# Fusing the output projection, token mixing and feed-forward of a Perceiver layer into one straight-line program

### What does this kernel compute?

```python
x = x + xattn(layernorm(x), ctx, w_q, w_kv, w_out, b_out)        # softmax(q k^T / 8) v, then @ w_out + b_out
x = x + time_mix(layernorm(x), ...)
x = x + relu(layernorm(x) @ w1 + b1) @ w2 + b2

def time_mix(x, ...):
    shifted = pad(x, one row of zeros ahead)[:, :-1]
    k_in = x * mix_key        + shifted * (1 - mix_key)          # the same for v_in and r_in
    k, v, r = k_in @ Wk.T, v_in @ Wv.T, sigmoid(r_in @ Wr.T)
    td = exp(-exp(time_decay))
    for t: e = exp(time_first + k[t]); wkv[t] = (num + e*v[t]) / (den + e)
           num, den = td*num + exp(k[t])*v[t], td*den + exp(k[t])
    return (r * wkv) @ Wo.T + bo
```

### What does the change do?

The third and fourth program become one, `finish_layer`, with a fixed, hand-unrolled order of steps on each engine. The products of heads (`v`), the sums over heads (`y`), the transposes (`turn`), the mixing products (`mix`), their projection (`mixed_out`) and the feed-forward (`feed_in`, `feed_out`) of different chunks stand between one another. The token mixing is no longer made on VectorE: the weights are multiplied by the mixing shares once, and each product becomes two, with the tokens now and one token before. The sum over heads, and that over hidden blocks, stays in two PSUM banks across the steps, so two slots for attended heads and three for hidden blocks are enough. The scratch `o_scratch` gets another order (`by_pair`), written by the attention program in the same number of stores; one pair of heads then takes 9 products of 512 columns where it took 10, and its low parts one full-height operation where it took one over 64 partitions and twice the width. GpSimd does only the set-up of constants.

```diff
+def by_pair(o_dram):
+    return o_dram.rearrange("b c n -> (b c n)").rearrange("(j c b n) -> j c b n", j=NH // 2, c=DC, b=NB)
...
                 sp.wait_ge(o_done, b * SB + (half + 1) * (SB // 2))
                 w = SB // 2
-                dst = o_dram[bass.ds(b, 1), :, :].rearrange("a (k x) (i n) -> i x (a k) n", x=R, i=G)
+                dst = by_pair(o_dram)
                 for i in range(G):
                     src = o_t[i * R:(i + 1) * R, :, half * w:(half + 1) * w, :].rearrange("p k s x -> p k (s x)")
-                    sp.dma_start(dst[i, :, :, half * w * R:(half + 1) * w * R], src).then_inc(stored[half], 16)
+                    sp.dma_start(dst[2 * i + half, :, bass.ds(b, 1), :].rearrange("(k x) a n -> x k (a n)", x=R), src).then_inc(stored[half], 16)
...
 def attention_output(nc, w_kv, w_out, b_out, x, o_dram, resid):
+    PROJECTION.update(w_kv=w_kv, w_out=w_out, b_out=b_out, x=x, o_dram=o_dram)
+def mix_and_feed(nc, channels, squares, bo, w1, b1_cols, w2, b2, resid, out):
+    finish_layer(nc, channels, squares, bo, w1, b1_cols, w2, b2, resid, out, **PROJECTION)
+def finish_layer(nc, channels, squares, bo, w1, b1_cols, w2, b2, resid, out, w_kv, w_out, b_out, x, o_dram):
...
+    RAW, HIDS = 3, 3
+    LN, REC = 2 * CTT + 5, 7
...
+            def load(n):
+                c, j = divmod(n, HP)
+                if n >= RAW:
+                    sp.wait_ge(o_lo_done, n - RAW + 1)
+                src = by_pair(o_dram)[j, :, c * CB:(c + 1) * CB, :]
+                sp.dma_start(oa[n % RAW], src[0:P]).then_inc(o_in[n % RAW], 16)
+                for r in range(2):
+                    sp.dma_start(ob[n % RAW][r * DCB:(r + 1) * DCB], src[P:DC, :, r * NQ:(r + 1) * NQ]).then_inc(o_in[n % RAW], 16)
...
+            load(0)
+            load(1)
+            sp.dma_start(wo_raw, w_out.rearrange("(j p) n -> p j n", p=P)).then_inc(wo_in, 16)
+            sp.dma_start(channel[:, :, :], channels).then_inc(ch_in, 16)
+            sp.dma_start(b1_col[:, :], b1_cols).then_inc(ch_in, 16)
+            sp.wait_ge(wv_lo_done, 3)
+            load(2)
+            sp.wait_ge(bias_zero, 1)
+            for n, v in enumerate((b_out, bo, b2)):
+                for row in (0, BR - 1):
+                    sp.dma_start(bias_raw[row:row + 1, n, :], v.rearrange("(a n) -> a n", a=1)).then_inc(b_in, 16)
+            load(3)
+            load(4)
+            load(5)
+            for m in range(4):
+                sp.dma_start(square[:, m, :, :], squares[m, :, :].rearrange("(k p) n -> p k n", p=P)).then_inc(sq_in, 16)
+            sp.wait_ge(wo_lo_done, 1)
+            load_x(0)
+            for n in range(6, 12):
+                load(n)
+            load_x(1)
+            for n in range(12, 17):
+                load(n)
+            sp.wait_ge(sq_lo_done, 13)
+            sp.dma_start(w1_raw, w1.rearrange("(k p) n -> p k n", p=P)).then_inc(w1_in, 16)
+            for n in range(17, 27):
+                load(n)
+            sp.wait_ge(w1_lo_done, 1)
+            sp.dma_start(w2_raw, w2.rearrange("(f p) n -> p f n", p=P)).then_inc(w2_in, 16)
+            load(27)
+            sp.wait_ge(w2_lo_done, 1)
+            load_x(2)
+            load(28)
+            load_x(3)
+            for n in range(29, NC * HP):
+                load(n)
+            out_v = out.rearrange("(t b) q d -> (b q) t d", b=P // NQ)
+            for c in range(NC):
+                for half in range(2):
+                    sp.wait_ge(z_added, 2 * c + half + 1)
+                    tiles = slice(c * CTT + 2 * half, c * CTT + 2 * half + 2)
+                    sp.dma_start(out_v[:, tiles, :], resid[:, tiles, :]).then_inc(stored, 16)
+            sp.wait_ge(stored, 2 * NC * 16)
...
+                for dst, by in ((now_hi, channel[:, 2:5, :]), (before_hi, rest[:, :, :])):
+                    for m in range(3):
+                        for k in range(KB):
+                            nc.scalar.activation(dst[:, m, k, :], square[:, m, k, :], ACT.Copy, scale=by[:, m, k:k + 1]).then_inc(sq_hi_done, 1)
+                nc.scalar.activation(mo_hi[:, :, :], square[:, 3, :, :], ACT.Copy).then_inc(sq_hi_done, 1)
...
+            def hi(n):
+                s, r = n % 2, n % RAW
+                act.wait_ge(o_in[r], (n // RAW + 1) * 48)
+                if n >= 2:
+                    act.wait_ge(v_ready, n - 1)
+                nc.scalar.activation(oa_hi[s], oa[r], ACT.Copy)
+                nc.scalar.activation(ob_hi[s], ob[r], ACT.Copy).then_inc(o_hi_done, 1)
...
+            def at(n):
+                act.wait_ge(v_ready, n + 1)
+                if n >= 2:
+                    act.wait_ge(y_done, n - 1)
+                nc.scalar.activation(at_hi[:, n % 2, :], cols[n % 2][:, :], ACT.Copy).then_inc(at_hi_done, 1)
...
+            def relu(n):
+                f, s = n % FB, n % HIDS
+                act.wait_ge(f_ready, n + 1)
+                if n < HIDS:
+                    act.wait_ge(v_ready, NC * HP)
+                else:
+                    act.wait_ge(z_done, n - HIDS + 1)
+                nc.scalar.activation(hid_hi[s], cols[n % 2][:, :], ACT.Relu, bias=b1_col[:, f:f + 1])
+                nc.scalar.activation(hid[s], cols[n % 2][:, :], ACT.Relu, bias=b1_col[:, f:f + 1]).then_inc(hid_done, 1)
...
+                            dve.wait_ge(sq_hi_done, n)
+                            nc.vector.scalar_tensor_tensor(dst[:, m, k, :], square[:, m, k, :], by[:, m, k:k + 1], bits(hi_part[:, m, k, :]),
+                                                           ALU.mult, ALU.subtract).then_inc(sq_lo_done, 1)
...
+            def lo(n):
+                s, r = n % 2, n % RAW
+                dve.wait_ge(o_hi_done, n + 1)
+                nc.vector.tensor_tensor(oa_lo[s], oa[r], bits(oa_hi[s]), ALU.subtract)
+                nc.vector.tensor_tensor(ob_lo[s], ob[r], bits(ob_hi[s]), ALU.subtract).then_inc(o_lo_done, 1)
+            def at(n):
+                dve.wait_ge(at_hi_done, n + 1)
+                nc.vector.tensor_tensor(at_lo[:, n % 2, :], cols[n % 2][:, :], bits(at_hi[:, n % 2, :]), ALU.subtract).then_inc(at_lo_done, 1)
...
-            def mix(c):
-                for k in range(KB):
-                    now, before = xnT[:, k, :, 1:NQ + 1], xnT[:, k, :, 0:NQ]
-                    dve.wait_ge(tp_read[0], c * KB + (k + 1))
-                    nc.vector.tensor_tensor(diff[:, k, :, :], now, before, ALU.subtract).then_inc(diff_done, 1)
-                for k in range(KB):
-                    before = xnT[:, k, :, 0:NQ]
-                    for m in range(3):
-                        if m == 0:
-                            dve.wait_ge(diff_done, c * KB + (k + 1))
-                        if not (fresh(c) and k == 0):
-                            dve.wait_ge(mix_lo, c * NM + (3 * k + m - 2))
-                        nc.vector.scalar_tensor_tensor(mixed[:, m, :, :], diff[:, k, :, :], channel[:, 2 + m, k:k + 1],
-                                                       before, ALU.mult, ALU.add).then_inc(mix_done, 1)
...
-            def values(c, j, first):
-                i = j % DEEP
-                pe.wait_ge(oa_lo_done, c * HP + (j + 1))
-                pe.wait_ge(ob_lo_done, c * HP + (j + 1))
-                if not (first and j < 2):
-                    pe.wait_ge(at_lo_done, c * HP + (j - 1))
+            def v(n):
+                s, j = n % 2, n % HP
+                if n == 0:
+                    pe.wait_ge(wv_lo_done, 3)
+                pe.wait_ge(o_lo_done, n + 1)
+                if n >= 2:
+                    pe.wait_ge(at_lo_done, n - 1)
+                a_hi, a_lo = ([t[s][:, :, r * NQ:(r + 1) * NQ] for r in range(2)] for t in (oa_hi, oa_lo))
+                w_hi, w_lo = ([t[:, j, r:r + 2, :].rearrange("p z d -> p (z d)") for r in range(2)] for t in (wva_hi, wva_lo))
+                terms = [t for r in range(2) for t in ((w_hi[r], a_hi[r]), (w_lo[r], a_hi[r]), (w_hi[r], a_lo[r]))]
+                terms += [(wvb_hi[:, j, :], ob_hi[s]), (wvb_lo[:, j, :], ob_hi[s]), (wvb_hi[:, j, :], ob_lo[s])]
+                for m, (w, o) in enumerate(terms):
+                    last = nc.tensor.matmul(batches(cols[s][:, :]), w, o, start=m == 0, stop=m == len(terms) - 1)
+                last.then_inc(v_ready, 1)
...
+            def y(n):
+                s, c, j = n % 2, n // HP, n % HP
+                for t in range(CTT):
+                    if j == 0:
+                        biased(t, 0)
+                    tok = slice(t * P, (t + 1) * P)
+                    for m, (a, w) in enumerate(((at_hi, wo_hi), (at_hi, wo_lo), (at_lo, wo_hi))):
+                        last = nc.tensor.matmul(sums[t // 2][:, t % 2 * DM:(t % 2 + 1) * DM], a[:, s, tok], w[:, j, :], start=False,
+                                                stop=j == HP - 1 and m == 2, skip_group_check=True)
+                    if j == HP - 1 and t == 1:
+                        last.then_inc(y_half, 1)
+                last.then_inc(y_done, 1)
+            def mix(c, o, m):
```

(212 more changed lines are left out.)

753 lines of the change are left out of this document (255 added, 498 removed).

### Where does the old version spend its time?

One profiled execution on the slowest core, in us unless ns is written; L12 is line 12 of the kernel. 1 busy time (PEld: TensorE's weight loads), 2 busy tenths in 40 slices (PEclk: granted clock), 3 DMA queues, 4 the chain that ended last, 5 costly groups with the idle time before them and its releaser, 6 DMA issues. The chain is left out here.

```text
span 2573.1 us, 43052 instructions
## 1 busy us (share of the span) xinstructions
PE 2355.1 (92%) x13872; PEld 2145.3 (83%) x13872; DVE 1710.9 (66%) x2666; ACT 1516.0 (59%) x2459; POOL 1700.7 (66%) x873
## 2 busy tenths in 40 slices
PE   4969999999999999999999999999999947855777
PEld 3649999999999999999999999999999945744666
DVE  7766666666666666666666666666666626768762
ACT  4646666666666666666666666666666525543342
POOL 2007788888888888888888888888888632023452
PEclk9989999999999999999999999999999968986888
DMA  5957878888788888888777788878888549910000
GB/s 158 259 155 190 193 193 198 194 192 193 194 192 195 199 194 195 197 198 197 192 193 195 192 193 200 196 192 199 196 198 195 131 102 219 187 50 0 9 9 17
DMA packets 387378, 434.18 MB, mean 169 GB/s; under 512 B 45652, under 2 KB 362232, under 8 KB 387320
## 3 DMA queue, kind: packets, MB, share of 16 engines
q1 hardware_dynamic: 387320, 433.45, 69.2%
HBM read 162.73 MB, written 52.43 MB: 84 GB/s over the span
## 5 line engine op out<-in xcount | busy, mean ns | idle before, releaser
L550 POOL TENSOR_TENSOR p_pt_lo<-p_landed,p_pt_hi 128x768 fp32r<-128x768 f32 (+1 forms) x512 | 1005.1, 1985 | 359.9 <-ACT p_pt_hi L614 359.9
L789 PE MATMUL p_acc<-p_nat,p_pt_hi 128*128 128x384 f32 x3328 | 978.5, 362 | 14.1 <-POOL p_pt_lo L550 13.8
L791 PE MATMUL p_acc<-p_nat,p_pt_lo 128*128 128x192 f32 x3328 | 845.7, 254 | 0.0
L646 ACT ACTIVATE p_prob<-p_scores,p_negmax 128x800 f32<-128x800 f32 (+1 forms) x512 | 471.2, 926 | 515.7 <-DVE p_negmax L719 515.7
L773 PE MATMUL p_scores<-p_ct_hi,p_q_hi 128*128 128x512 f32 (+2 forms) x2048 | 710.2, 350 | 24.2 <-DVE p_ct_hi L746 13.8
L773 PE MATMUL p_scores<-p_ct_hi,p_q_lo 128*128 128x512 f32 (+2 forms) x2048 | 705.1, 348 | 0.0
L725 DVE STREAM_TRANSPOSE turned<-p_prob 128x1664 f32<-128x1664 f32 x256 | 489.5, 1912 | 317.0 <-ACT p_prob L646 317.0
L789 PEld LDWEIGHTS p_acc<-p_nat,p_pt_hi 128*128 128x128 f32 x3328 | 630.7, 190 | 16.5 <-issue 13.7
L791 PEld LDWEIGHTS p_acc<-p_nat,p_pt_lo 128*128 128x128 f32 x3328 | 640.8, 193 | 0.0
L614 ACT ACTIVATE p_pt_hi<-p_landed 128x768 fp32r<-128x768 f32 (+1 forms) x512 | 432.3, 892 | 159.2 <-PE p_acc L791 152.5
L773 PEld LDWEIGHTS p_scores<-p_ct_hi,p_q_hi 128*128 128x128 f32 x2048 | 388.8, 190 | 71.9 <-issue 14.3
(11 more groups left out here) (190 smaller groups left out, 2652.9 us busy)
## 6 DMA issues: line engine op xcount, KB each, us to landing
p_landed<-turned SPq DMA_DIRECT2D x2048, 104.0 KB, 2.2
shared<-in_ctx SPq DMA_DIRECT2D x96, 312.0 KB
o_scratch<-shared SPq DMA_DIRECT2D x256, 96.0 KB, 2.6
qk_scratch<-p_out_a SPq DMA_DIRECT2D x16, 1024.0 KB, 4.6
p_oa<-o_scratch SPq DMA_DIRECT2D x32, 512.0 KB, 6.0
p_stage<-qk_scratch SPq DMA_DIRECT2D x31, 512.0 KB, 3.9
p_stage<-qk_scratch SPq DMA_DIRECT2D x62, 256.0 KB, 4.2
p_stage<-in_ctxT SPq DMA_DIRECT2D x31, 401.0 KB, 3.2
```

The source lines that it names most:

```text
L550: nc.gpsimd.tensor_tensor(pt_lo[:, t0:t1, :, :], by_tile(slot, t0, t1), bits(pt_hi[:, t0:t1, :, :]), ALU.subtract).then_inc(pt_lo_done, 1)
L646: nc.scalar.activation(prob[:, lo:hi], scores[:, S0 + lo:S0 + hi], ACT.Exp, bias=negmax[:, par:par + 1], accum_out=rowsum[:, par, h:h + 1] ...
L789: nc.tensor.matmul(acc[k % 2][:, 0:2 * DC], pt_hi[:, t, :, :].rearrange("p i x -> p (i x)"), x[:, t, :], start=t == 0, stop=False, skip_gr ...
L791: last = nc.tensor.matmul(acc[k % 2][:, 0:DC], pt_lo[:, t, :, :].rearrange("p i x -> p (i x)"), x[:, t, 0:DC], start=False, stop=t == KT - ...
```

### How long did it take before?

| what | us |
|---|---|
| median of three runs | 2571.8 (2565.84 to 2573.11) |
| profiled execution, its own time | 2574.86 |
| its span in the profile | 2573.1 |
| granted TensorE clock, mean of the span | 0.958 of full |
| TensorE matmuls busy | 2355.1 (92%) |
| VectorE busy | 1710.9 (66%) |
| ScalarE busy | 1516.0 (59%) |
| GpSimd busy | 1700.7 (66%) |
| DMA, hardware queue | 433.45 MB, 69.2% of 16 engines |

### Faster or slower?

The edit saved 4.2% of the run time.

| | us |
|---|---|
| before, median | 2572.45 (2565.84 to 2576.3) |
| after, median | 2463.22 (2462.41 to 2464.89) |
| ratio after / before | 0.9579, 95% interval 0.9558 to 0.9599 |
| forecast | 2471 (2435 to 2510) |

The account below looks back on a forecast made before the run. After attention, TensorE was taken to bound the kernel, with VectorE close behind: 2102 us attention + 19 start + 300 products + 45 waits of the fixed order and early loads + 5 last store = 2471 us, range 2435 to 2510.

Parts of the forecast that it names:

- Waits filled by other products: Tail after attention: products of other chunks fill most of 180 us that are waits or half-clock time on TensorE.
- 19 aside for the start: Between attention's end and the first matmul of the tail: 19 us in the sum, from 19.43 us idle before.
- 272 us of products at full clock: TensorE's tail before the change: matmuls and transposes priced at about 151 + 113 + 8 us.
- The products' own time: TensorE's tail after the change: 177 + 115 + 8 = 300 us, about 28 us of products added.
- 45 us for waits of the fixed order and early loads: Fused tail: TensorE waits left by the fixed order and early loads, 45 us in the sum.
- 5 us for the last store: End of the kernel: the last store adds 5 us to the sum.
- VectorE close behind TensorE, so that some waits stay: Fused tail: VectorE estimated at 275 us, close behind TensorE's 300 us, so some waits stay.
- Less vector work as part of the gain: Tail: VectorE loses mixing and half the low part of one load, but takes over GpSimd's subtractions; no separate saving given.
- Attention unchanged: Attention loop, ending at 2101.8 us: keeps its time, as its stores only land elsewhere.
- The way to a slower kernel: Tail: VectorE's near-full queue and doubled mixing products block each other, waits stay 180 us, total 2600 us; chance of slower 0.03.

### Why the time fell by 109 us, and how the forecast of 2471 us fared

The main cause is the order of the steps, shown by runs that change nothing or little else. The fused kernel takes 2463.2 us. With the same instructions but the whole projection ahead of mixing and feed-forward it took 2510.0 us. With the old order of passes in the rest too (and 40 low parts on GpSimd) it took 2578.7 us, against 2571.2 us for the kernel before beside it. About 47 us of the gain thus come from putting the projection between the steps of mixing, and up to 69 us from the finer order of mixing and feed-forward. Together that is more than the 109 us, as the other parts of the change, taken in the old order, cost 7 us net. The 69 us hold about 14 us of an awkward place of one split (an estimate from another pair of runs), and the effect of GpSimd in the old order, which was not measured apart.

- **Waits filled by other products: right, and nearly the whole effect.** The forecast said that most of 180 us of waits and half-clock time would go. By its own prices there were 142.5 us of idle time, of which it had set 19 aside for the start, and 57 us that TensorE was busy beyond the 272 us of products at full clock (328.8 - 272). Not all of the 57 us was slow clock: about 9 us are 32 products that add a bias, which the forecast priced like others of 256 columns, at 0.126 us. In the fused trace at full clock such a product takes 0.31 us from start to start, and the matmul ahead of it 0.09 us more than usual (32 times 0.27 us, an estimate). Idle time fell to 40.6 us, while the granted clock of the tail rose from 0.83 to 0.94.
- **The products' own time: right for the large ones, too low for the bias.** Forecast were 300 us at full clock and 28 us more than before. Leaving out 144 mixing products lowered TensorE's busy time by 34.2 us, 0.24 us each, beside the 0.23 us used. The measured busy time is 323.9 us, so about 24 us are not in the 300. From start to start, the 48 bias products took 15.1 us instead of 6, and the matmul ahead of each some 0.09 us more than usual: 13 us together. Mixing products at 0.24 us add some 2 us. Value products took 0.257 us on average, 8 us more than at 0.23 us; the clock was not full in the early tail (0.84 in the stretch from 2120 to 2150 us).
- **45 us for waits of the fixed order and early loads, and 5 us for the last store: the waits were set too high, and another term hid it.** TensorE was idle 40.6 us: 19.6 at the start, 3.4 behind its last matmul, and 17.6 in between, of which 12.1 stand at early head pairs while VectorE splits weights, 2.8 at two later ones, and 2.7 at one transpose. So the 45 us were 17.6, and the 24 us that the 300 lacked made up for it. That the total came out within 8 us is thus partly luck: two sizes missed by some 25 us each, in opposite directions.
- **VectorE close behind TensorE, so that some waits stay: true of one stretch only.** Forecast 275 us, measured 249.4 us of a 364.5 us tail. It was nearly full only between 2240 and 2270 us, 29.62 of 30 us. It costs little as it stands, but with half of the mixing products left out it was busy 87 of 90 us from 2210 to 2300 us, and only 21 of the 34 us saved on TensorE came through in the median (27 in the profiled execution).
- **Less vector work as part of the gain: the forecast gave it no price of its own, and it brought no net gain.** Mixing in the weights alone, in the kernel before, took 2584.0 us against 2571.2 us, 13 us slower: idle time fell by 17 us, and the added products raised busy time by 30 us. GpSimd's part is worth little too: giving it back 40 subtractions in the fused order took 2466.3 us, 3 us more, with overlapping intervals of the ratio.
- **Attention unchanged: right.** TensorE is busy 2017.8 and 2017.7 us up to 2090 us. Attention's last matmul came 3.2 us earlier in the fused trace, in groups that ran at the lower clock in one trace and in part not in the other. The changed order of the scratch was not tried by itself, but it need not be the cause: in two kernels that keep the old attention program, attention ended at 2097.3 and at 2102.4 us.
- **The way to a slower kernel (VectorE's queue and the doubled products holding each other up, 2600 us) did not come with the new order.** With the old order and the same products it nearly did, at 2578.7 us with 116.4 us of idle TensorE, though VectorE was busy only 233.9 of 475.0 us. So it was not a full queue that held TensorE there; the order of the steps is what is left. In the kernel before with mixing in the weights, one split placed between two recurrences instead of ahead of them cost 14 us.

On the clock: in the kernel before, TensorE was busy 21.75 of 50 us in the mixing stretch and the granted clock was 0.64, so much of it ran at 1.2 instead of 2.4 GHz; in the fused kernel it was busy all of 2360 to 2390 us at 1.00. The page "TensorE: Matmul & The Clock Gate" of the Trainium skill, in its Part 1, says that the gate sets the clock by how busy the array has lately been, and the trace agrees. Filling a wait therefore paid twice here: 102 us of idle time went, and the busy time fell by 5 us with at least 26 us (112 products at 0.23 us) more work in it.

What stays open: how the 69 us split between the finer order, the awkward place of the split and GpSimd in that order.

### What carries over to other kernels?

Read the idle time of the limiting engine in the stretch itself, and ask whether independent work of a neighbouring stage could stand there; here the fused program in the old order was no faster than the kernel before (2579 against 2571 us), and in the new order it took 2463 us. Extra products that take work off another engine may be hidden by such an order, but alone in the old one they cost 13 us. After each filling, look which engine is next (here VectorE, 87 of 90 us with half of the mixing products left out), since it caps what further savings on the first bring. And price small matmuls from rows of their own: 48 bias products cost 13 us more here than their columns suggested.

### What did the runs show of the hardware?

VectorE instructions with two or more inputs from SBUF ran up to 2.6 times longer beside a GpSimd subtraction. In the fused kernel a multiply-add of 128x512 took 743 to 750 ns in all 8 cases; with the low parts on GpSimd the same instruction took up to 1769 ns, when it stood beside a GpSimd instruction of 1.63 us. The one behind it, 683 to 690 ns in the fused kernel, took 1784 ns beside the next. A subtraction that takes one input from PSUM took 0.68 us beside the next GpSimd instruction. The page "SBUF — State Buffer" of the Trainium skill, in "Who interferes with whom", says that two SBUF inputs contend with a GpSimd instruction that reads SBUF, and that one such input does not; the trace agrees in both. Here the effect hardly shows in the total, 3 us, as TensorE had other work.

A matmul that adds a bias (33 rows, 256 columns) took 0.31 us until the next one started at full clock, where a product of 128 rows and 256 columns took 0.12 us. Why it does was not tried.
